# Moving the sum of squares of y ahead on ScalarE, and the input sums one step earlier

## What was changed

Three orders are changed; no instruction is added or removed. On SyncE, `st_load` (a tile of the next image for the sums) is issued ahead of `residual`. On ScalarE, each `x_sums` and the `x_totals` behind them run one step earlier. And `y_square` (with `y_totals`) moves from the end of the step to between `side(i, 0)`, which writes mu, and `size(i, 0)`; so it stands ahead of `side(i, 1)`, which writes mv.

```diff
@@ block.sync
                 if i + 2 < TOTAL:
                     x_load(i + 2)
+                if b + 1 < B and o < STILES:
+                    st_load(b + 1, o)
                 if 0 <= i - DCN_STEP:
                     residual(i - DCN_STEP)
-                if b + 1 < B and o < STILES:
-                    st_load(b + 1, o)
@@ block.scalar
             for i in range(TOTAL):
                 b, o = divmod(i, CHUNKS)
                 c, e = i - DW_STEP, i - DCN_STEP - 1
-                if b + 1 < B and 1 < o <= STILES + 1:
-                    x_sums(b + 1, o - 2)
-                    if o == STILES + 1:
+                if b + 1 < B and 0 < o <= STILES:
+                    x_sums(b + 1, o - 1)
+                    if o == STILES:
                         x_totals(b + 1)
...
                     finish(c, 0)
                 offset(i, 0)
                 side(i, 0)
+                if e >= 0:
+                    y_square(e)
+                if b and o == 3:
+                    y_totals(b - 1)
                 size(i, 0)
                 offset(i, 1)
                 side(i, 1)
                 size(i, 1)
                 if c >= 0:
                     finish(c, 1)
-                if e >= 0:
-                    y_square(e)
-                if b and o == 3:
-                    y_totals(b - 1)
                 if i + 1 < TOTAL:
                     sides(i + 1)
```

## The program it belongs to

```python
def _L0_conv_ref(x, w_off, b_off, w_dcn, b_dcn):      # deformable: offsets below 1 pixel, one pair for each channel
    off = (sigmoid(conv2d(x, w_off, b_off, 1, 1)) - 0.5) * 2.0
    ...                                               # ix, iy: own position minus the offset, reflected at the edges
    sampled = v00 * (1 - wy) * (1 - wx) + v01 * (1 - wy) * wx + v10 * wy * (1 - wx) + v11 * wy * wx
    return conv2d(sampled.reshape(b, c, h, w), w_dcn, b_dcn, 1, 1)

def _L1_conv_ref(x, w1, b1, w2, b2):                  # depthwise, 3x3 taps computed from the pooled image
    pooled = x.mean(axis=(2, 3))
    kernels = (relu(pooled @ w1 + b1) @ w2 + b2).reshape(b, 32, 3, 3)
    ...                                               # grouped 3x3 convolution
x = x + _L0_conv_ref(_gn(x), ...)                     # _gn: group norm, 16 groups, no affine part
x = x + _L1_conv_ref(_gn(x), ...)
```

## Baseline

| | |
|---|---|
| median of 3 runs | 1547.74 us (1547.14 to 1548.88) |
| profiled execution | 1548.88 us, span 1547.0 us |
| TensorE busy | 1475.4 us (95%), granted clock 0.993 |
| VectorE busy | 1357.7 us (88%) |
| ScalarE busy | 1052.8 us (68%) |
| GpSimd busy | 363.2 us (23%) |
| chain that ended last | PE 81%, DVE 14%, issue 2%, DMA 1%, ACT 1% |
| DMA engines, mean busy share | q1 64.5% |

### One profiled run, no edit

The page is one execution under the profiler, slowest core; times in us unless marked ns, Lnnn a source line. Parts: engine busy times, 40 slices in busy tenths (PEclk is TensorE's granted clock), DMA queues, the critical chain, the costliest instruction groups (busy, mean ns, idle before and its releaser), DMA issues.

```text
span 1547.0 us, 28833 instructions
## 1 busy us (share of the span) xinstructions
PE 1475.4 (95%) x11472; PEld 627.7 (41%) x11472; DVE 1357.7 (88%) x1264; ACT 1052.8 (68%) x1594; POOL 363.2 (23%) x394
## 2 busy tenths in 40 slices
PE   2878888999999999999999999999999999999998
PEld 1333333444444444444444444444444444444443
DVE  3999999999988999989998999989999899989930
ACT  4767667775777667776677766877678775656533
POOL 5000512206031330405112060311503133050010
PEclk9999999999999999999999999999999999999999
DMA  7365455775867667675778566767577765756467
GB/s 258 114 195 158 135 161 172 220 211 176 253 194 241 176 207 228 213 217 174 209 223 253 174 207 200 232 203 216 174 235 212 228 193 170 217 159 204 134 176 258
DMA packets 226726, 308.61 MB, mean 199 GB/s; under 512 B 17056, under 2 KB 168992, under 8 KB 226592
## 3 DMA queue, kind: packets, MB, share of 16 engines
q1 hardware_dynamic: 225040, 305.22, 64.5%
q0 software_dynamic: 1552, 1.55, 0.3%
HBM read 190.28 MB, written 38.14 MB: 148 GB/s over the span
## 4 chain that ended last, share of the span: by engine, by line
PE 81%; DVE 14%; issue 2%; DMA 1%; ACT 1%; POOL 0%; SPq 0%; DVEq 0%; ACTq 0%; POOLq 0%
PE z L400 39%; PE dc L440 23%; PE dw L473 14%; DVE nb L792 3%; PE z L473 3%; DVE nb L814 2%; DVE nb L812 2%; DVE nb L809 2%; DVE xv L799 1%; DVE nb L818 1%; DVE yr L835 1%; DVE nb L816 1%; DVE nb L800 1%; PE sm L521 1%; DMA yr<-in_planes 1%
## 5 line engine op out<-in xcount | busy, mean ns | idle before, releaser
L400 PE MATMUL z<-xv,wos 128*64 128x384 f32 x4608 | 763.9, 487 | 9.6 <-DMA xv<-in_x 6.9
L400 PEld LDWEIGHTS z<-xv,wos 128*64 128x64 f32 x4608 | 329.7, 136 | 427.0 <-issue 419.4
L440 PE MATMUL dc<-sr,wds 128*32 128x384 f32 x2304 | 423.3, 513 | 32.0 <-DVE yr L835 31.3
L440 PE MATMUL dc<-sh,wds 128*32 128x384 f32 x2304 | 423.7, 513 | 0.0
L792 DVE COPY_PREDICATED nb<-mu,xv 128x2280 f32<-128x2280 uint16 x96 | 269.2, 2804 | 28.8 <-ACT mu L609 28.6
L602 ACT ACTIVATE du<-z,ob 128x768 f32<-128x768 f32 x96 | 86.5, 901 | 239.9 <-PE z L400 236.6
L440 PEld LDWEIGHTS dc<-sr,wds 128*32 128x32 f32 x2304 | 133.0, 109 | 272.0 <-issue 271.9
L473 PE MATMUL dw<-yh,wy 128*64 128x388 f32 x616 | 229.6, 494 | 0.0
L473 PE MATMUL dw<-yr,wy 128*64 128x388 f32 x616 | 229.6, 494 | 0.0
L623 ACT ACTIVATE nb<-xv 128x2292 f32<-128x2292 f32 x96 | 203.2, 2117 | 11.6 <-DVE sr L823 9.6
L812 DVE TENSOR_TENSOR nb<-nb,du 128x1536 f32<-128x1536 f32 x96 | 169.4, 1764 | 3.3
(11 more groups left out here) (122 smaller groups left out, 1492.0 us busy)
## 6 DMA issues: line engine op xcount, KB each, us to landing
xv<-in_x SPq DMA_DIRECT2D x272, 384.0 KB, 4.7
yr<-in_xr SPq DMA_DIRECT2D x96, 392.0 KB, 6.3
out<-ot SPq DMA_DIRECT2D x96, 388.0 KB, 5.8
yh<-yr SPq DMA_DIRECT2D x178, 196.0 KB, 5.3
st<-in_planes SPq DMA_DIRECT2D x56, 576.0 KB, 7.5
sh<-sr SPq DMA_DIRECT2D x160, 194.0 KB, 2.8
sh<-sr SPq DMA_DIRECT2D x32, 145.5 KB, 2.5
yr<-in_planes SPq DMA_DIRECT2D x8, 576.0 KB, 10.3
```

The lines of the kernel that those rows point to most:

```text
L400: last = nc.tensor.matmul(acc[m], weights[:, kx, :], view[:, :, kx:kx + W], start=kx == 0, stop=kx == 2)
L440: last = nc.tensor.matmul(dc[m, q, 0:NB * PAIRS], weights[:, kx, q], view[:, :, cols], start=first, stop=final)
```

## A guess before measuring

VectorE was taken to bound the kernel until about 300 us, TensorE after. 1547.7 + 9 (stalls) + 0.5 (single waits) gave about 1557 us, 8 times in 10 between 1551 and 1563.

## Measured

Run time went up by 1.5%.

The kernel takes 1570.92 us (median of 4 runs, 1569.38 to 1572.87) against 1547.51 us (with a fourth run of the kernel before): 1.015 of the time before, 95% interval 1.0133 to 1.0168. The forecast was slower, by 9.5 us; it is slower by 23.4 us.

What follows compares the result with a forecast made beforehand.

Steps and rivals of the forecast that it cites:

- VectorE would stand about 0.6 us a step: VectorE-bound stage: mask mv there 3.65 us after the first copy began, copy needs 2.94; stall up to 0.71, taken as 0.6.
- the mask mv used to be written well before VectorE ended its step: ScalarE, kernel before: mv was written well before VectorE's step ended, ahead of the square of y.
- this counts in 15 steps (4 to 18), 9 us: VectorE-bound stage before about 300 us: the whole stall lands on the path, 15 steps at 0.6 us, 9 us.
- VectorE has 0.6 us a step to spare behind 300 us, and that the stall just uses it up: From 300 us on, TensorE-bound: some 0.6 us of a 15 us step is spare, used up; 0.5 us allowed for single waits.
- the earlier sums and the swapped loads cost nothing, as their engines have slack: Sums moved earlier and tile load ahead of the residual: engines have slack, nothing gained, nothing lost.
- The way to the other side: First stage: VectorE's waits and TensorE's idle time hide the mask; 1547.7 us, or 1545; chance within 0.2% 0.12, faster 0.06.

## Afterwards

### Why the prediction was wrong in size, and right in direction

**The main cause.** The square of y was put ahead of the mask mv on ScalarE, and the square can't start before VectorE has evacuated chunk i-4, at the very end of its last step. ScalarE runs in program order, so mv, which doesn't need that chunk, waits too, and with it VectorE's second masked copy, which starts 3.58 us after the first instead of 2.90 to 3.07. With only the square put two operations further on, behind mv, the changed kernel fell from 1570.9 to 1553.5 us, 17.4 of the 23.4 us that the change had cost. With only the square moved, the kernel before rose from 1547.2 to 1560.8 us. With the square of one chunk earlier in the same new place, so that it waits for nothing, the changed kernel took 1555.4 us: so it is the wait, and the work of 0.93 us is at most a small part. The Trainium skill, "Perfetto Trace Analysis", section "Tensor Engine Instruction (MATMUL, LD_WEIGHTS)", says that the execution queues of ScalarE, VectorE and GpSimd are strictly first in, first out. The trace agrees: in the step at 721 us of the changed kernel ScalarE stands idle for 2.01 us in front of the square, and the weight (`size`, L616), which needs nothing of the square, starts 0.94 us after it.

**That VectorE would stand about 0.6 us a step: right.** It measured 0.57 in plain steps (3.58 against 3.01).

**That the mask mv used to be written well before VectorE ended its step: not so.** In steps 5 to 22 of the kernel before, mv was done between 1.0 us before VectorE began its first copy of the step and 2.4 us after. That was still in time for the second copy, so the size of the stall came out right all the same.

**That this counts in 15 steps (4 to 18), 9 us: the count was too small.** The stage in which VectorE bounds the kernel didn't end when the depthwise convolution joined at step 19. With only the square moved, the kernel lost 9.9 us in those 15 steps, another 2.9 us in steps 19 to 23, and hardly more later: by the start of the first masked copy it was 13.0 us behind at the last step, and the time rose by 13.7 us. Single steps cost more than the plain stall: 1.5 us the one in which the totals of y, moved with the square, stand ahead of the mask too (the second copy starts 4.52 us after the first, before 3.01), and about 1 us each the last chunk of an image and the first of the next, whose mask has a mirrored row to be written as well (4.01 and 4.12 us, before 3.07 and 3.04).

**That VectorE has 0.6 us a step to spare behind 300 us, and that the stall just uses it up: nearly right, and its consequence was missed.** A plain VectorE step measured 14.5 us before, 0.75 us below the 15.25 us of TensorE, and 15.0 to 15.1 us after, which leaves about 0.2 us. A kernel with no slack left is not a kernel with a small cost: every other delay now goes into the end. The prediction allowed 0.5 us for that. The changed kernel lost 8.9 us between steps 24 and 95, where with the square alone it lost 0.8 us, and with the earlier sums and swapped loads alone nothing.

**That the earlier sums and the swapped loads cost nothing, as their engines have slack: this step failed.** No row stood behind that slack but the mean load, ScalarE 68% busy, and a mean doesn't say when the input is there. The sums stand in ScalarE's order ahead of the mask mu of the same step. Their tile is issued one step ahead instead of two, and in time that is less than a step: SyncE issues it late in its step, behind a shift that waits for VectorE, so ScalarE was free for it 4.3 us after the issue, while the landing takes 7.0 us (medians, changed kernel). ScalarE stood for tiles 133.3 us there and 0 before. Sums and loads moved alone cost 5.7 us; with the square at its new place too, they took the kernel from 1560.8 to 1570.9 us, 10.1 us, as the delays were no longer caught up. With the sums moved and the loads in their old order the wait for tiles rose from 127.5 to 174.4 us and the time from 1552.8 to 1564.7 us, so the landing sets that cost; with the swap of the loads alone the kernel took 1547.9 us, no change. Whether the place of the sums in ScalarE's order has a share in the 5.7 us isn't shown. The Trainium skill, "DMA: Bandwidth & Descriptors", section "Rules for kernel authors", advises to issue a DMA early and to wait on its semaphore late. The trace agrees: one step between issue and use gave 133.3 us of waits, two steps gave none.

**The way to the other side,** TensorE's idle time hiding the late mask, didn't come about: from 60 to 320 us TensorE waited 34.7 us for VectorE's evacuation with the square moved alone, against 31.3 us before. Its idle time there is itself a wait for VectorE, and can hide nothing of it.

**Open:** how the 4 us that the two parts cost together beyond their sum divide over the later steps wasn't tried. The pivot on GpSimd, for which ScalarE waited 28.4 us at the first tile of six images, can be a share, and GpSimd itself waited 25.1 us for these tiles to land. In the six images that have one before and one behind them, the first masked copy of the second step came 16.1 to 18.6 us after that of the first step in the changed kernel, against 15.6 us with the square moved alone. It wasn't isolated.

### What to carry to other kernels

Before an operation is moved up in an engine's order, ask what it waits for and what stands behind it: on an engine that works in program order its wait is handed to all that follow, even where the engine is idle a third of the time. Compare the length of the loop through both engines (here 15.09 us) with the rate of the bounding engine (15.25 us) rather than adding up stalls: a stall that only uses up the slack makes every other small delay count. And an early use of a load needs an equally early issue: measure the time from the issue to the moment at which the using engine is free, not the steps between them in program order. Here one step of 15 us was 4.3 us (median).

### What the runs showed of the hardware

The order of two loads on one queue, which moved nothing by itself (ratio 1.0003), was worth 11.9 us (1564.7 against 1552.8) once the data was used within one step: an issue 0.5 us later and a median landing 0.4 us longer, behind 392 KB of another load, added 46.9 us to the waits for the tiles. From 200 to 300 us TensorE's granted clock averaged 0.93 of its full 2.4 GHz in the changed kernel, 0.96 with the square moved alone and 1.00 before, with TensorE busy for 88.77, 88.16 and 90.00 us. So it was lower where TensorE idled more, but not in the order of the idle time. VectorE bounded that stage, and whether the clock cost anything there wasn't tried.
